# Masks of the row-maximum banks moved behind a pair's products, and an opening whose low parts and stores are ordered anew

**Profile.** One profiled execution on the slowest core, in us unless ns is written; L12 is line 12 of the kernel. 1 busy time (PEld: TensorE's weight loads), 2 busy tenths in 40 slices (PEclk: granted clock), 3 DMA queues, 4 the chain that ended last, 5 costly groups with the idle time before them and its releaser, 6 DMA issues.

```text
span 1064.5 us, 26710 instructions
## 1 busy us (share of the span) xinstructions
PE 1007.2 (95%) x10372; PEld 793.5 (75%) x10372; DVE 915.8 (86%) x1547; ACT 791.6 (74%) x992; POOL 741.6 (70%) x620
## 2 busy tenths in 40 slices
PE   4688999999999999999999999999999988999997
PEld 2455777887778787777887778787887856878776
DVE  7877799999999999999999999997757667888887
ACT  4474877778787877877778787877788677888885
POOL 3366889989899998989989899997778682000000
PEclk9896999999999999999999999998999999999999
DMA  8387343716435362553715445362730554023100
GB/s 219 116 276 163 78 118 59 155 41 126 93 74 144 49 139 67 100 121 55 154 40 127 103 64 137 57 136 61 202 122 20 219 88 73 13 77 59 31 11 10
DMA packets 141072, 106.37 MB, mean 100 GB/s; under 512 B 112361, under 2 KB 116978, under 8 KB 140178
## 3 DMA queue, kind: packets, MB, share of 16 engines
q1 hardware_dynamic: 140946, 104.67, 42.5%
HBM read 36.28 MB, written 17.89 MB: 51 GB/s over the span
## 4 chain that ended last, share of the span: by engine, by line
PE 47%; POOL 27%; issue 15%; DVE 7%; ACT 2%; DMA 1%; POOLq 0%; SPq 0%; DVEq 0%; ACTq 0%
POOL prob_lo L480 22%; PE psB L1169 8%; PE psA L1193 5%; PE psA L1196 5%; POOL qk L1013 3%; PE psB L1223 3%; PE psB L1225 3%; PE psA L1403 3%; PE psB L1227 3%; PE psB L1419 3%; PE psB L1421 2%; PE psA L1405 2%; PE psA L1404 2%; PE psB L1420 2%; DVE mxp L613 2%
## 5 line engine op out<-in xcount | busy, mean ns | idle before, releaser
L480 POOL TENSOR_TENSOR prob_lo<-prob,prob_hi 128x512 f16<-128x512 f32 x468 | 552.5, 1205 | 67.4 <-ACT prob L878 63.6
L877 ACT ACTIVATE prob_hi<-psA 128x1024 f16<-128x1024 f32 (+1 forms) x288 | 281.9, 979 | 156.7 <-PE psA L1196 84.2
L613 DVE TENSOR_REDUCE mxp<-psB 128x1 f32<-128x512 f32 (+3 forms) x640 | 347.7, 600 | 22.6 <-PE psB L1174 11.2
L878 ACT ACTIVATE prob<-psA 128x1024 f32<-128x1024 f32 (+1 forms) x288 | 280.7, 975 | 0.0
L1193 PE MATMUL psA<-Qx,Kx 69*128 69x512 f32 (+3 forms) x640 | 241.6, 382 | 3.0 <-ACT prob L878 2.2
L1223 PEld LDWEIGHTS psB<-v,prob_hi 128*128 128x128 f16 x2176 | 201.1, 96 | 57.6 <-issue 27.5
L1223 PE MATMUL psB<-v,prob_hi 128*128 128x65 f16 x2176 | 235.9, 194 | 8.2 <-POOL prob_lo L480 6.5
L1225 PE MATMUL psB<-v,prob_hi 128*128 128x64 f16 x2176 | 234.8, 196 | 0.0
L1227 PE MATMUL psB<-v,prob_lo 128*128 128x65 f16 x2176 | 233.1, 192 | 0.0
L1196 PE MATMUL psA<-Ql,Kl 128*128 128x512 f32 (+3 forms) x640 | 230.6, 371 | 0.0
L1169 PE MATMUL psB<-Kx,Qx 68*128 68x512 f32 (+3 forms) x640 | 207.5, 414 | 4.9 <-DVE mxp L613 3.4
(11 more groups left out here) (186 smaller groups left out, 1440.8 us busy)
## 6 DMA issues: line engine op xcount, KB each, us to landing
Kl<-qk_parts SPq DMA_DIRECT2D x128, 128.0 KB, 3.0
Ql<-qk_parts SPq DMA_DIRECT2D x64, 192.0 KB, 3.3
Kx<-qk_parts SPq DMA_DIRECT2D x64, 128.0 KB
v<-v_scratch SPq DMA_DIRECT2D x32, 256.0 KB, 5.6
att_scratch<-att SPq DMA_DIRECT2D x14, 512.0 KB, 4.1
Qx<-qk_parts SPq DMA_DIRECT2D x32, 192.0 KB
v_scratch<-prob_hi SPq DMA_DIRECT2D x16, 256.0 KB, 2.5
v_scratch<-prob_lo SPq DMA_DIRECT2D x16, 256.0 KB, 2.7
```

Of the source, the lines that this page charges most:

```text
L480: engine.tensor_tensor(strip(prob_lo, h, j), prob[:, j % (2 * NP), c0:c1], strip(prob_hi, h, j), ALU.subtract).then_inc(s_pl[low_by(h, j)], 1)
L613: red = dve.tensor_reduce(mxp[:, qt, k0 // TB:k0 // TB + 1], ring(k)[:, col:col + w], AX.X, ALU.max)
L877: act.activation(prob_hi[:, 2 * n:2 * n + 2, :].rearrange("p a b -> p (a b)")[:, c0:c1], scores, ACT.Exp)
L878: act.activation(prob[:, 2 * (p % NP):2 * (p % NP) + 2, :].rearrange("p a b -> p (a b)")[:, c0:c1], scores, ACT.Exp).then_inc(s_exp, 1)
```

**Old kernel.**

- time, median of 3 runs: 1065.99 us (1065.67 to 1068.83)
- time of the profiled execution: 1066.27 us
- span of the profiled execution: 1064.5 us
- mean granted clock of TensorE: 0.982
- busy: TensorE, VectorE, ScalarE, GpSimd: 95%, 86%, 74%, 70%
- GB/s moved by DMA between 50 and 80 us: 225, 293, 292 in each 10 us
- TensorE busy from 150 to 650 us (heads): 494.93 of 500 us

**Reference program.**

```python
def attention(x, w_qkv, b_qkv, w_out, b_out):
    q, k, v = split(einsum('bsd,dhf->bshf', x, w_qkv) + b_qkv)
    q, k = rope(q), rope(k)
    scores = einsum('bhqd,bhkd->bhqk', q, k) / sqrt(192) + alibi
    weights = softmax(where(causal == 0, -1e9, scores))
    return einsum('bshd,hdm->bsm', einsum('bhqk,bhkd->bqhd', weights, v), w_out) + b_out

def experts(x, Wg, bg, W1, b1, W2, b2):
    probs = sigmoid(x @ Wg + bg)
    weights = probs * (probs > 0.5)
    h = relu(einsum('td,edh->eth', x, W1) + b1[:, None, :])
    return einsum('te,etd->td', weights, einsum('eth,ehd->etd', h, W2) + b2[:, None, :])

sa, ca, ga, sb, cb, gb = split(silu(c) @ wmod, 6)      # |ga|, |gb| at least 0.25, signs kept
x = x + ga * attention(layernorm(x) * (1 + ca) + sa, ...)
return x + gb * experts(layernorm(x) * (1 + cb) + sb, ...)
```

**Patch.** In the opening only the first block of queries and keys is projected ahead of the value steps; blocks 1 to 3 follow in steps 0 to 2. The low parts of the input blocks 1 to 3 and of head 0's queries and keys are computed by GpSimd, where VectorE did it. The high rows of head 0 are placed from step 4 on instead of step 3; its low rows in four pieces, one ahead of the stores of steps 8 to 11 each, instead of all at step 8. In the heads, the mask matmuls of the maximum banks come behind all ring products of their pair, and banks with and without masks have semaphores of their own. In pairs 7 and 15 VectorE takes the low parts of weights ahead of the row maxima. The order of the matmuls that score a pair for the softmax is unchanged.

```diff
+MAX_MASKED = [any(g[4] for g in segments) for segments in MAXES]
+MASKED = [any(g[0] >= TPB * STRIPS[j][0] for j in (2 * p, 2 * p + 1) for g in STRIPS[j][1]) for p in range(NPAIR)]
...
+LOWS_FIRST = (7, 15)
...
-FIRST_PROJ_AT = {(0, 2): 0, (0, 3): 1, (1, 0): 3, (1, 1): 5, (1, 2): 7, (1, 3): 9, (2, 0): 11, (2, 1): 13, (2, 2): 15, (2, 3): 16}
+FIRST_PROJ_AT = {(0, 1): 0, (0, 2): 1, (0, 3): 2, (1, 0): 5, (1, 1): 6, (1, 2): 7, (1, 3): 9, (2, 0): 11, (2, 1): 13, (2, 2): 15, (2, 3): 16}
 FIRST_HIGH_AT = {(0, 0): 0, (0, 1): 1, (0, 2): 2, (0, 3): 3, (1, 0): 7, (1, 1): 9, (1, 2): 11, (1, 3): 13}
-FIRST_ROPE_AT = {(0, 2): -1, (0, 3): 0}
-FIRST_LOW_AT = {(0, 0): 0, (0, 1): 1, (0, 2): 2, (0, 3): 3}
-PLACE_HIGH_AT, PLACE_LOW_AT = 3, 8
+FIRST_ROPE_AT = {(0, 1): 0, (0, 2): 1, (0, 3): 2}
+PLACE_HIGH_AT, PLACE_LOW_AT = 4, (8, 9, 10, 11)
...
-            def first_low(b):
-                c = slice(b * TB, (b + 1) * TB)
-                dve.wait_ge(s_mod, 2 * (b + 1))
-                dve.tensor_tensor(hTl[:, c], qk[:, c], hTh[:, c], ALU.subtract).then_inc(s_v0, 1)
-                n[0] += 1
-                mark["hTl", b] = n[0]
...
-                wait(dve, s_mm, g.count(NM, m + 1))
+                masked = MAX_MASKED[m]
+                wait(dve, s_mm[masked], g.count(MAX_MASKED.count(masked), MAX_MASKED[:m + 1].count(masked)))
...
+            def lows(h, p, attend, maximum):
+                for j in (2 * p, 2 * p + 1):
+                    if attend and j < NS and low_by(h, j) == 0:
+                        weights_low(dve, h, j)
+                    elif maximum and j >= NS and low_by(h.plus(1), j - NS) == 0:
+                        weights_low(dve, h.plus(1), j - NS)
...
+                    if p in LOWS_FIRST:
+                        lows(h, p + LOW_LEAD, attend, maximum)
...
-            first_low(0)
+            dve.wait_ge(s_mod, 2)
+            link(dve.tensor_tensor(hTl[:, 0:TB], qk[:, 0:TB], hTh[:, 0:TB], ALU.subtract), "hTl")
...
-            first_low(1)
-            rope(first, 1, psB[:, 3, :])
-            first_low(2)
-            first_low(3)
...
-            for step in range(-1, STEPS):
+            for step in range(STEPS):
                 k = step % VR
-                if 0 <= step < NT:
...
-                    rope(first, b, psB[:, b - 2, :])
-                for g, b in at_step(FIRST_LOW_AT, step):
-                    low_block(first.plus(g), b)
+                    rope(first, b, psB[:, (b + 2) % NB, :])
...
+            def parts_low(g, b):
+
...
+                pool.wait_ge(s_hi, NB * g + b + 1)
+                pool.tensor_tensor(qk_parts[g][:, 1, t], qk[:, t], qk_parts[g][:, 0, t],
...
+            for b in range(1, NB):
+                c = slice(b * TB, (b + 1) * TB)
+                pool.wait_ge(s_mod, 2 * (b + 1))
+                pool.tensor_tensor(hTl[:, c], qk[:, c], hTh[:, c], ALU.subtract).then_inc(s_xl, 1)
             for b in range(NB):
                 sum_block(first, b)
-            projection_weights_low(first.plus(1))
+                if b:
+                    parts_low(0, b - 1)
+                else:
+                    projection_weights_low(first.plus(1))
+            parts_low(0, NB - 1)
...
-            def max_bank(g, k):
+            def max_products(g, k):
                 m = RING[k][1]
                 if m == 0:
                     wait(pe, s_ke[g.par], g.turns(KX))
                 if m == LATE_MAX:
                     wait(pe, s_kx[g.par], g.turns(KX))
-                first = True
-                for qt, k0, w, col, diagonal in MAXES[m]:
+                for n, (qt, k0, w, col, diagonal) in enumerate(MAXES[m]):
                     mm = pe.matmul(ring(k)[:, col:col + w], Qx[0:KA, g.par, qt * P:(qt + 1) * P],
-                                   Kx[0:KA, g.par, k0:k0 + w], start=first, stop=True, skip_group_check=True)
-                    first = False
+                                   Kx[0:KA, g.par, k0:k0 + w], start=(n == 0), stop=True, skip_group_check=True)
+                if not MAX_MASKED[m]:
+                    mm.then_inc(s_mm[0], 1)
+
+            def max_masks(k):
+                m = RING[k][1]
                 for qt, k0, w, col, diagonal in MAXES[m]:
                     if diagonal:
                         mm = pe.matmul(ring(k)[:, col + w - P:col + w], eye16[:], maskq[:], start=False, stop=True,
                                        skip_group_check=True)
-                mm.then_inc(s_mm, 1)
+                if MAX_MASKED[m]:
+                    mm.then_inc(s_mm[1], 1)
+
+            def max_bank(g, k):
+                max_products(g, k)
+                max_masks(k)
...
+                    ring_products(h, p, maximum, placing, projecting)
+                    if not maximum:
+                        output_products(p)
+                    if maximum and (index(h) or p >= AHEAD):
+                        for k in RING_AT[p]:
+                            if RING[k][0] == "max":
+                                max_masks(k)
+                    if scoring:
+                        score_products(scored, ahead % NPAIR)
+                        score_masks(ahead % NPAIR)
...
-            for b in range(2):
-                pe.wait_ge(s_v0, mark["hTl", b])
-                project(first, b, psB[:, 2 + b, :])
+            pe.wait_ge(s_v0, mark["hTl"])
+            project(first, 0, psB[:, 2, :])
...
-                    pe.wait_ge(s_v0, mark["hTl", step // TPB])
+                    wait(pe, s_xl, step // TPB)
...
-            def place_low(g, part):
+            def place_low(g, part, halves=(0, 1)):
...
-                for i in range(2):
+                for i in halves:
...
-                if t == PLACE_LOW_AT:
-                    place_low(first, 0)
-                    place_low(first, 1)
+                if t in PLACE_LOW_AT:
+                    k = PLACE_LOW_AT.index(t)
+                    place_low(first, k // 2, (k % 2,))
```

More of the change, by code:

```diff
@@ L366, in build @@
         s_xn = sem("normalised_input_turned")
+        s_xl = sem("input_block_low_by_gpsimd")
         s_mod = sem("input_block_modulated")
@@ L403, in build @@
         s_lo = sem("qk_low_part")
-        s_mm = sem("max_bank_scored")
+        s_mm = [sem("max_bank_scored"), sem("max_bank_masked")]
         s_red = sem("max_bank_reduced")
@@ L697, in slot @@
                         maxima(h.plus(1))
[L698 to L702, removed]
+                    if p not in LOWS_FIRST:
+                        lows(h, p + LOW_LEAD, attend, maximum)
                     for g, b in blocks_at(LOW_AT, p, h, projecting, attend and placing):
@@ L719, in _ @@
             rope(first, 0, psB[:, 2, :])
-            first_low(1)
-            rope(first, 1, psB[:, 3, :])
-            first_low(2)
-            first_low(3)
             dve.wait_ge(s_set, POOL_MAXIMA)
-            for step in range(-1, STEPS):
+            for step in range(STEPS):
                 k = step % VR
-                if 0 <= step < NT:
+                if step < NT:
                     dve.wait_ge(s_vcopy_a, step + 1)
@@ L1037, in rotate @@
                 pool.tensor_tensor(qk[:, t], qk[:, t], rope_sin[:, b % 2, :], ALU.subtract).then_inc(s_qk, 1)
-            def second_low(b):
+            def parts_low(g, b):
                 t = slice(b * TB, (b + 1) * TB)
-                pool.wait_ge(s_hi, NB + b + 1)
-                pool.tensor_tensor(qk_parts[1][:, 1, t], qk[:, t], qk_parts[1][:, 0, t],
+                pool.wait_ge(s_hi, NB * g + b + 1)
+                pool.tensor_tensor(qk_parts[g][:, 1, t], qk[:, t], qk_parts[g][:, 0, t],
                                    ALU.subtract).then_inc(s_lo, 1)
@@ L1066, in _ @@
                 if b:
-                    second_low(b - 1)
-            second_low(NB - 1)
+                    parts_low(1, b - 1)
+            parts_low(1, NB - 1)
             for b in range(NB):
@@ L1180, in turn_maxima, with score_products @@
                 pe.transpose(ring(k)[0:NT, 0:P], mx[:], eye[:]).then_inc(s_mt, 1)
-            def score(h, p):
+            def score_products(h, p, signal=True):
                 if p == 0:
@@ L1197, in score, with score_masks @@
                                        skip_group_check=True)
+                if signal and not MASKED[p]:
+                    mm.then_inc(s_sc, 1)
+            def score_masks(p, signals=1):
                 for j in (2 * p, 2 * p + 1):
@@ L1203, in score @@
                                            skip_group_check=True)
-                mm.then_inc(s_sc, 1)
+                if MASKED[p]:
+                    mm.then_inc(s_sc, signals)
+            def score(h, p):
+                score_products(h, p)
+                score_masks(p)
             def weigh(h, j):
@@ L1229, in weigh, with ring_products, output_products @@
                 mm.then_inc(s_pv, 1)
+            def ring_products(h, p, maximum, placing, projecting):
+                for k in RING_AT[p] if index(h) or p >= AHEAD else ():
```

(40 more changed lines are left out.)

**Forecast.** Prediction: opening bound by the value steps and head 0's row maxima, a chain through VectorE; heads bound by TensorE. 8 us from the opening and 2 us from the heads sum to 10 us: 1056 us, range 1048 to 1064.

**Effect.** Run time stayed within half a per cent, up by 0.39%.

The changed kernel takes 1071.0 us (median of 6 executions, 1069.2 to 1073.1) against 1066.8 us: a ratio of 1.0039, 95% interval 1.0023 to 1.0056. It is slower by some 4 us, where 10 us less were forecast.

A forecast was written before the change was run, and what follows sets the result against it.

The forecast's parts named there:

- The three terms: Opening: first value step about 4 us earlier, low parts off VectorE 2 us net, low rows placed in pieces 2 us.
- the deduction for the busy DMA: Opening, at the stores: DMA already moves nearly 300 GB/s, so not everything adds up; 8 us less before the first exponential.
- Heads bound by TensorE: In the heads TensorE hardly idles and sets the pace; VectorE is nearly full too; 2 us kept as gain.
- fewer switches: Heads: grouping masks saves some four of ten product-to-mask switches per head, about 0.1 us each, 6 us at most, 2 kept.
- rival: Heads: later masked banks and moved low parts idle VectorE 0.2 us in 5 masked pairs per head, 16 us; slower: chance 0.09.

**Why the prediction was wrong.**

**The main cause.** The changed kernel is slower because each head grew from 45.6 to 46.6 us, and over the heads that costs more than the opening saves. More than half of it, 0.56 of 0.97 us, is one order on TensorE: in pair 11 the mask of a bank of maxima now stands behind a projection that has to wait for a bank. With the projection moved behind that mask and nothing else, one execution took 1060.3 us, where the changed kernel took 1071.0. With the new opening alone, and masks and low parts inside the heads as before, the kernel took 1056.2 us, 0.9912 of the kernel before; the two moves inside the heads bring it to 1.0039. The ratios differ by 1.27%, 13.5 us, the medians by 14.8 us, and the traces show 13.2 us of it between the first and the last placement of negated maxima.

**The opening: right.** The forecast was 8 us less before the first exponential, from a first value step 4 us earlier, low parts taken off VectorE (2 us), and stores no longer held up by the low rows (2 us). The first value step came 5.0 us earlier (35.23 to 30.22), the idle stretch of 3.27 us on VectorE shrank to 0.51 us, and the first exponential came 8.4 us earlier (103.95 to 95.51). In the four other measured kernels with the same opening it came 7.4 to 10.0 us earlier. The three terms were not undone one by one, so their shares stay open; they add up to 8 already, and the deduction for the busy DMA that the forecast spoke of is not in the number. GpSimd was slower at the low parts, as expected: three took 3.73 us, where VectorE had needed 0.69 us for one in the median.

**Heads bound by TensorE: the step that failed.** The prediction read 494.93 busy us of 500 on TensorE and took it as the engine that sets the pace; fewer switches on it should give 2 us net, and VectorE, "nearly full too", was a deduction from that. The heads took 13.2 us more instead. A matmul's recorded time overlaps the next one's (in the kernel before, one of 0.40 us is followed after 0.23 us), and it holds waits: two products that take 0.70 us with their banks free took 1.01 us in pair 10 of the kernel before. So a TensorE that waits for buffers still looks almost full. From pair 7 to the maxima of a head VectorE has no gap at all in the kernel before: reductions, low parts and rotary terms follow each other, and the last of them, the maxima, release the matmul on TensorE that turns them. In such a stretch what arrives late lengthens the head: VectorE got 0.87 us of new gaps, and the head grew by 0.97.

**What the late masks cost.** Products of maxima and projections take three PSUM banks in turn, the ring. In pair 11 the ring gets three banks of maxima and then a projection. Moved behind all ring products of the pair, the mask of the third bank stands behind the projection, and the projection waits until VectorE has reduced a bank of the ring. VectorE then idles 0.53 us at that bank, the maxima come later, and TensorE waits 0.48 us for them. With the projection moved behind the mask and nothing else, a head took 46.02 us; the one order is worth 0.56 us per head. The diff shows it ahead of any run: the projection is in the same loop as the products, and the masks come after the loop. The prediction priced a delay of the masked banks only as a rival, alike in each masked pair, and did not look at what now stands ahead of each mask.

**What the early low parts cost.** In pair 7 a low part of 0.68 us goes ahead of two reductions. TensorE's three products of pair 8 then take 1.54 us instead of 0.94, as they wait for banks of the ring, and what is left of that reaches VectorE in pair 11 as a gap of 0.34 us. With the masks at their banks and only these low parts early, a head took 45.92 us instead of 45.64. The prediction named this move only within that rival and gave it no price of its own.

**The gain from fewer switches: right in kind, too large, and not on the path.** The forecast took 0.1 us per switch, four per head, 6 us at most. Two groups made into one saved 0.07 us in pairs 2 and 6 and 0.01 in pair 12, and in pair 0, where the products now wait for a bank, 0.24 us were lost. With only the masks late, TensorE came from the turning of one head's maxima to pair 8 of the next in 31.72 us instead of 31.76, and the head was 0.55 us longer all the same.

**The other side was named and given too small a chance.** The rival was 0.2 us of VectorE's idle time in each of five masked pairs, 16 us over the heads, 1072 us, with a chance of 0.09 for slower. Its sum is close to what happened (13.2 us, 1071.0 us), but by luck: a head has six masked pairs, one of them holds 0.53 us, the other masked banks together cost about 0.1 us per head, and the early low parts 0.28.

**What to carry to other kernels.**

Find the engine without gaps in the stretch that the change touches, in the timeline of one period, before a saving on another engine is counted: here TensorE, busy 99%, was the one that waited. When work is moved behind a loop, list what the loop can put ahead of it in every iteration; one projection in one of 18 pairs was most of the loss. A cost per period has to be multiplied by the periods: an opening's 8 us against 1 us in each head is lost after eight heads.

**What the runs showed of the hardware.**

TensorE's granted clock fell to its lower level (1.2 of 2.4 GHz) at places that differ between the profiled executions. The changed kernel's windows (engines as in its heading; then granted clock, DMA share, GB/s):

```profile
core 0: us, PE busy (x) PEld busy (x) DVE busy (x) ACT busy (x) POOL busy (x), PEclk, DMA share, GB/s
...
90.00:100.00 10.00, 8.13 (x24) 5.79 (x24) 3.58 (x7) 5.01 (x6) 2.48 (x3) 0.50 1.15 172
...
890.00:895.00 5.00, 5.00 (x17) 3.93 (x16) 1.90 (x4) 2.45 (x4) 0.00 (x0) 0.68 0.17 41
```

From 889.9 us, after 3.4 us of idle time that ended at 888.9, its matmuls followed each other at 0.43 us; the kernel before had the full clock in the same window and 0.23 us. The kernel before had such a stretch in its last head:

```profile
740.00:742.00 2.00, 2.00 (x21) 1.98 (x20) 0.00 (x0) 0.44 (x1) 0.89 (x1) 0.50 0.70 162
```

TensorE had idled there for 1.17 and 0.70 us. The kernel with the new opening alone has the same two idle times at that place and kept the full clock, and its last distance of placements is 39.81 us against 42.82. Whether that stretch belongs to the kernel before or to this execution is open; the mean granted clock was 0.977 to 0.982 in thirteen executions of the kernel before and 0.983 to 0.987 in six of the changed one. So part of the time that the new kernels save can be clock, which is why heads in the middle of a profile, at the full clock, were compared.

VectorE's subtraction of two operands in SBUF (low part of a block, 128x512) took 0.68 us at the least and 1.40 us in the median of 56. In the heads between 200 and 460 us each of the 24 took 1.32 to 1.53 us, and each had started while GpSimd was busy with an operation of its own. One of them:

```profile
439.82 1.40 DVE L601 TENSOR_TENSOR qk_parts<-qk,qk_parts 128x512 fp32r<-128x512 f32 x1
...
439.51 2.73 POOL L485 TENSOR_TENSOR prob_lo<-prob,prob_hi 128x512 f16<-128x512 f32 x2 [0.27 <-ACT prob L878]
```

The Trainium skill, page "SBUF — State Buffer", section "SBUF: two separate sides", says that such an operation and one of GpSimd that reads SBUF take the same port pair, and that the one that starts first holds it for its whole instruction; these rows agree. So a low part has a price that hangs on where it starts: the one behind the maxima took 0.68 us before and 1.40 us after (459.61 to 461.01), when the later maxima moved it into GpSimd's work.
